# The output bias of three attentions as a third product on TensorE instead of a gated add on GpSimd

**Profiler page.** How to read it: one execution, slowest core, us unless ns; L and a number is a source line. 1 busy time by engine, 2 the same in 40 slices (tenths; PEclk the granted TensorE clock), 3 DMA queues, 4 the chain that set the end, 5 groups by cost and what they waited for, 6 DMA issues and landing times.

```text
span 2351.6 us, 39168 instructions
## 1 busy us (share of the span) xinstructions
PE 2090.6 (89%) x15625; PEld 1528.2 (65%) x15625; DVE 1243.2 (53%) x2705; ACT 736.7 (31%) x1465; POOL 508.7 (22%) x737
## 2 busy tenths in 40 slices
PE   6898799867989999985897899988999999998887
PEld 3455688733559999963553355567876777775587
DVE  3565122256784222235566977757743545455587
ACT  3432121133421111123333333412224443332563
POOL 2321200064433200036221332310000000000365
PEclk9998899978998999987899999999999999998889
DMA  2003677410105399931100111394300000000000
GB/s 95 2 2 108 255 292 278 167 34 14 42 10 199 123 324 342 327 121 41 37 2 21 70 72 54 117 331 179 108 19 1 1 1 1 1 20 1 1 17 21
DMA packets 63995, 226.35 MB, mean 96 GB/s; under 512 B 13876, under 2 KB 38980, under 8 KB 48840
## 3 DMA queue, kind: packets, MB, share of 16 engines
q1 hardware_dynamic: 59208, 211.27, 25.1%
q0 software_dynamic: 4608, 12.59, 1.6%
HBM read 182.40 MB, written 41.43 MB: 95 GB/s over the span
## 4 chain that ended last, share of the span: by engine, by line
PE 78%; DVE 10%; issue 4%; POOL 4%; ACT 3%; DMA 2%; SPq 0%; DVEq 0%; POOLq 0%; ACTq 0%
PE bank L1239 14%; PE bank L1253 7%; PE bank L868 5%; PE bank L1785 5%; PE bank L1843 5%; PE bank L449 4%; PE bank L472 4%; PE bank L1732 4%; PE bank L137 3%; PE bank L409 3%; PE bank L926 3%; PE bank L936 3%; PE bank L861 2%; PE bank L445 2%; PE bank L483 2%
## 5 line engine op out<-in xcount | busy, mean ns | idle before, releaser
L1239 PE MATMUL bank<-block_T,expert_w 128*128 128x128 f32 (+1 forms) x2352 | 279.2, 277 | 1.6 <-issue 1.6
L1239 PEld LDWEIGHTS bank<-block_T,expert_w 128*128 128x128 f32 (+1 forms) x2352 | 270.6, 188 | 14.1 <-issue 9.3
L1441 DVE TENSOR_TENSOR hidden<-silu,bank 128x256 f32<-128x256 f32 x202 | 78.5, 389 | 282.3 <-ACT silu L1329 282.3
L154 POOL TENSOR_SCALAR ln_var_eps<-ln_mean_var 128x1 f32<-128x1 f32 x128 | 31.3, 245 | 861.9 <-DVE ln_mean_var L149 861.6
L1329 ACT ACTIVATE silu<-bank 128x256 f32<-128x256 f32 x202 | 72.3, 358 | 402.6 <-PE bank L1239 401.2
L137 PE MATMUL bank<-identity,x_normed 128*128 128x128 f32 x256 | 57.8, 314 | 115.7 <-DVE x_normed L162 105.9
L182 DVE SCALAR_TENSOR_TENSOR x_residual<-bank,gates,x_residual 128x256 f32<-128x256 f32 x80 | 38.7, 484 | 229.5 <-PE bank L483 111.8
L597 DVE TENSOR_REDUCE row_max<-bank 128x4 bf16<-128x512 f32 x192 | 123.1, 683 | 58.8 <-PE bank L431 58.2
L1525 POOL DMA_INDIRECT gathered<-sorted_y,pos_int x48 | 48.7, 1015 | 475.6 <-DMA sorted_y<-block_out 464.0
L1253 PE MATMUL bank<-expert_w,hidden 128*128 128x256 f32 (+1 forms) x588 | 141.6, 383 | 0.0
L137 PEld LDWEIGHTS bank<-identity,x_normed 128*128 128x128 f32 x256 | 32.7, 154 | 152.1 <-issue 107.9
(11 more groups left out here) (280 smaller groups left out, 4120.7 us busy)
## 6 DMA issues: line engine op xcount, KB each, us to landing
expert_w<-in_L_experts SPq DMA_DIRECT2D x39, 1536.0 KB, 9.0
expert_w<-in_L_experts SPq DMA_DIRECT2D x23, 2176.0 KB, 8.7
combine_exp_rows<-slot_logits SPq DMA_DIRECT2D x16, 1024.0 KB, 3.9
expert_w<-in_expert_w SPq DMA_DIRECT2D x11, 1024.0 KB, 8.3
dispatch<-combine_exp_rows SPq DMA_DIRECT2D x10, 1024.0 KB, 4.9
block_rows<-sorted_x SPq DMA_DIRECT2D x62, 128.0 KB, 8.5
sorted_y<-block_out SPq DMA_DIRECT2D x62, 128.0 KB, 8.8
slot_logits<-combine_exp_rows SPq DMA_DIRECT2D x6, 1024.0 KB, 4.8
```

The costliest lines, as they stand in the source:

```text
L1239: mm = t.matmul(c.banks[o][0:m, at:at + P], w[:, col:col + m], x_in[:, k, :], start=k == 0, stop=k == KD - 1)
L1441: v.tensor_tensor(self.hid[s % 2][0:m, gr[0]:gr[0] + len(gr), :], self.silu[number % 2][0:m, 0:size].rearrange("p (c t) -> p c t", t=P), c ...
```

**Timings so far.**

| | before |
|---|---|
| median of 3 runs | 2356.72 us |
| profiled execution, its time | 2353.06 us |
| profiled execution, its span | 2351.6 us |
| TensorE (PE) busy | 2090.6 us (89%) |
| VectorE (DVE) busy | 1243.2 us (53%) |
| ScalarE (ACT) busy | 736.7 us (31%) |
| GpSimd (POOL) busy | 508.7 us (22%) |
| mean granted clock of TensorE | 0.942 |
| VectorE idle until the output products (L483) | 111.8 us, 45 times |
| VectorE idle until GpSimd's add of the bias (L738) | 10.8 us, 2 times |

**Task.**

```python
x = x + jnp.tanh(g_xattn[0]) * _L0_xattn_ref(_layernorm(x, axis=-1), ctx_1024, ctx_1024, ...)
x = x + jnp.tanh(g_ffn[0]) * _L0_ffn_ref(_layernorm(x, axis=-1), ...)
...
def _L2_xattn_ref(query, key, value, Wq, bq, Wk, bk, Wv, bv, Wo, bo):
    ...
    Q = proj(query, Wq, bq)
    K = proj(key, Wk, bk)
    V = proj(value, Wv, bv)
    scores = jnp.einsum('bhqd,bhkd->bhqk', Q, K) / np.sqrt(dk).astype(jnp.float32)
    attn = jax.nn.softmax(scores, axis=-1)
    out = jnp.einsum('bhqk,bhkd->bhqd', attn, V)
    out = out.transpose(0, 2, 1, 3).reshape(B, -1, D)
    return jnp.einsum('bsd,ed->bse', out, Wo) + bo
```

**Change tried.** GpSimd's add of the bias, the scaling of the bias by the gate on VectorE, and the signals for both go. The bias is kept as one row instead of a copy on all 128 partitions. The output projection of a tile gets a third product into the same bank: a row of ones (1 x 128) times the row of the bias (1 x 256). The gate is then applied to the sum by the update that was there before.

```diff
--- before.py
+++ after.py
@@ -85,7 +85,6 @@
         pair = lambda name: [self.named(f"{name}_of_{which}") for which in ("attention", "mixture")]
         self.ln_var, self.ln_rstd = pair("ln_variance"), pair("ln_rstd")
         self.xn_ready, self.xn_turned, self.xnT_ready = pair("x_normed"), pair("x_normed_turned"), pair("x_normed_T")
-        self.x_gated = self.named("x_with_output_bias")
 
     def named(self, name, unit=1):
 
@@ -302,13 +301,13 @@
         if earlier:
             c.at = earlier.lasting_end
             self.wq, self.wk, self.wv, self.wo = earlier.wq, earlier.wk, earlier.wv, earlier.wo
-            self.bq, self.bk, self.bv, self.gbo, self.bq4 = earlier.bq, earlier.bk, earlier.bv, earlier.gbo, earlier.bq4
+            self.bq, self.bk, self.bv, self.bo, self.bq4 = earlier.bq, earlier.bk, earlier.bv, earlier.bo, earlier.bq4
             self.ones2, self.kT, self.v2, self.kb = earlier.ones2, earlier.kT, earlier.v2, earlier.kb
         else:
             self.wq, self.wk, self.wv = t("wq", [P, KD, D]), t("wk", [P, KD, D]), t("wv", [P, KD, D])
             self.wo = t("wo", [P, KD, D])
             self.bq, self.bk = t("bq", [P, KD]), t("bk", [P, KD])
-            self.bv, self.gbo = t("bv", [P, D]), t("gated_bo", [P, D])
+            self.bv, self.bo = t("bv", [P, D]), t("bo_row", [1, D])
             self.bq4 = t("bq_of_one_head", [P, KD, 4])
             self.ones2 = t("ones_of_two_heads", [P, 2, 32])
             self.kT = [t("keys_T", [P, KD, self.tok]) for _ in range(2)]
@@ -340,7 +339,6 @@
         self.shifted, self.exped = sig("scores_less_max"), sig("probabilities")
         self.weighed, self.o_kept = sig("values_weighed"), sig("attention_normed")
         self.o_projected = sig("attention_projected")
-        self.gbo_set = sig("gated_output_bias")
         if mask:
             self.pair_loaded = [sig(f"pair_loaded{i}", 16) for i in range(2)]
             self.pair_biased = sig("pair_bias")
@@ -480,8 +478,8 @@
         i = c.turn((self.layer, "out", b))
         t.wait_ge(*self.o_kept.at(b + 1))
         for x in range(KD):
-            mm = t.matmul(c.banks[i][:, 0:D], self.o_col[b % 2][:, x, :], self.wo[:, x, :], start=x == 0, stop=x == KD - 1)
-        mm.then_inc(*self.o_projected.up())
+            t.matmul(c.banks[i][:, 0:D], self.o_col[b % 2][:, x, :], self.wo[:, x, :], start=x == 0, stop=False)
+        t.matmul(c.banks[i][:, 0:D], c.ones[0:1, 0:P], self.bo, start=False, stop=True).then_inc(*self.o_projected.up())
         c.freed[i] = c.of_tile(c.ln_var, self.s + 1, b)
 
     def carry_pe(self, g):
@@ -627,7 +625,6 @@
         c, v = self.c, self.c.nc.vector
         i = c.turn_bank[self.layer, "out", b]
         v.wait_ge(*self.o_projected.at(b + 1))
-        v.wait_ge(*c.x_gated.at(self.layer * B + b + 1))
         c.update(b, c.banks[i][:, 0:D], self.layer)
         v.wait_ge(*c.vstep.now())
         c.ln_stats(self.s + 1, b)
@@ -637,7 +634,6 @@
         v.wait_ge(*self.weights_loaded.at(4))
         for m in range(KD):
             v.tensor_scalar(self.bq4[:, m, :], c.sixteens, self.bq[:, m:m + 1], None, ALU.mult).then_inc(*self.set_up.up())
-        v.tensor_scalar(self.gbo, self.gbo, c.gates[:, self.layer:self.layer + 1], None, ALU.mult).then_inc(*self.gbo_set.up())
 
     def carry_dve(self, g):
         if g:
@@ -731,12 +727,7 @@
             for k in self.tail_steps(u):
                 self.tail.tail_pool(k, self.group, B)
             if u >= 4 and u % 2 == 0 and u // 2 - 2 < B:
-                b = u // 2 - 2
-                g.wait_ge(*c.of_tile(c.xn_ready, self.s, b))
-                if b == 0:
-                    g.wait_ge(*self.gbo_set.at(1))
-                g.tensor_tensor(c.x[:, b, :], c.x[:, b, :], self.gbo, ALU.add).then_inc(*c.x_gated.up())
-                c.ln_power(self.s + 1, b)
+                c.ln_power(self.s + 1, u // 2 - 2)
             for x in self.behind[u]:
                 self.pool_project(x)
 
@@ -761,13 +752,12 @@
         q.dma_start(self.wv, d[pre + "Wv"]).then_inc(*self.v_loaded.up())
         q.dma_start(self.bv, d[pre + "bv"].to_broadcast([P, D])).then_inc(*self.v_loaded.up())
         q.dma_start(self.wo, d[pre + "Wo"]).then_inc(*self.weights_loaded.up())
-        q.dma_start(self.gbo, d[pre + "bo"].to_broadcast([P, D])).then_inc(*self.weights_loaded.up())
+        q.dma_start(self.bo, d[pre + "bo"]).then_inc(*self.weights_loaded.up())
 
     def carry_sp(self, front):
 
         q = self.c.nc.sync
         q.wait_ge(*front.o_projected.at(B))
-        q.wait_ge(*self.c.x_gated.at((front.layer + 1) * B))
         self.sp_weights()
 
     def sp(self):
```

**After the run.** New time over old: 1.0126, so slower.

The changed kernel takes 2387.49 us (median of 4 runs, 2384.56 to 2390.05), against 2356.57 us for the kernel before in the same comparison. The ratio is 1.0126, with a 95% interval of 1.0106 to 1.0146: 31 us slower. Every executed time of the changed kernel lies above the predicted range.

What follows compares the result with a forecast made beforehand. TensorE was taken to set the pace in the first three attentions. 2356.7 us plus 14 for the third products, minus 7 and 1 for removed waits, gave about 2362.5, predicted as 2362 us, range 2351 to 2372.

Steps and rivals of the forecast that it cites:

- Where the adds stood: On GpSimd, 48 adds of 0.72 us, mostly off the path because each ends before the output product that VectorE awaits.
- The wait of 7 us: Attention 2, tile 0: VectorE waited 6.73 us for the add behind GpSimd's gathers, then TensorE 7.34 us; 7 us counted back.
- The other wait: One more wait of VectorE for GpSimd's add, about 4 us in the profile, of which 1 us was counted back.
- the size of the product: On TensorE, the third product as two more passes, about 0.43 us a tile, 20.6 us over 48 tiles.
- The share absorbed: 30% of the third products' 20.6 us falls into TensorE's idle gaps, leaving a cost of about 14 us.
- The 100 us stretch of attention 2: Steady stretch with TensorE busy 89.55 of 100 us, about 10 us idle, with some 14 tiles.
- the slower case: Third products cost 21 us unabsorbed and a wait merely moves to the gathers, giving 2375 us.

**Why the prediction was wrong.**

**The cause.** The changed kernel took 2387.49 us against 2356.57, 31 us more, above the predicted range of 2351 to 2372 us. TensorE sets the pace in these attentions, and the third product is what costs: with GpSimd's add kept and the product added, the kernel took 2394.72 us against 2358.59, 36 us more (26 to 46 by the interval). About 26 us of this, an estimate from the spacing of the tiles, are the product's own time with the two changes of shape around it. The other 10 us are what is left over; the runs' clocks account for about 8 of them, as shown below. Taking GpSimd's add away gives back 7 us. The sum, +29, agrees with the measured +31 within its interval (+25 to +34 us).

**Where the adds stood: right.** The prediction said that 48 adds of 0.72 us on GpSimd were nearly all off the path, and that one wait would come back, 7 us with 1 us of another. With neither add nor product the kernel took 2350.40 us against 2358.59, 0.28% less, about 7 us; against the kernel with both, the changed one is 7.2 us faster. The wait of 7 us, which the prediction placed at tile 0 of attention 2, is that of tile 1, whose product began at 1109.27 us and whose update waited until 1114.78 us. The other wait, 4.10 us, is at tile 1 of attention 0. With neither add nor product the stretches of those two attentions were 6.9 and 1.9 us shorter, where the prediction had 7 and 1.

**The failed step: the size of the product.** The prediction took the third product as two more passes at the spacing of the first two products, 0.43 us a tile, and let 30% of it vanish in gaps, 14 us in all. The share absorbed was near: 12 tiles of 48 hid all but 0.06 us behind ScalarE's keys. The price was not. In nearly all other tiles at full clock the next TensorE work came 0.72 us later. The starts of the passes in the trace show the parts: passes of 128 rows are 0.216 us apart; from the last pass of 128 rows to the first of one row it is 0.309 us, between the two passes of one row 0.320 us, and to the next work 0.305 us. So 0.93 us stand where one step of 0.22 us stood.

With the third product padded to 128 rows (127 of them zero) the same tile paid 0.43 us, exactly what the prediction had assumed, and the kernel took 2366.68 us against 2358.59, inside the predicted range. So the assumption fails at the single row. With 64 rows it paid 0.72 us again. Over tiles 4 to 14 of attention 0, where the clock is full in all four, the kernel before needs 94.53 us, that with 128 rows 97.56, that with 64 rows 100.16 and that with one row 100.14. That is 0.30 or 0.56 us a tile, the three tiles that hide the product among them; attention 1 pays 0.49 us a tile with one row (62.51 us from tile 4 to 9 instead of 60.05). Taken over all 48 tiles, which is an estimate, 32 x 0.56 + 16 x 0.49 is 26 us with one row, and 48 x 0.30 is 14.5 us with 128.

In attention 1 not all of this is TensorE's own. GpSimd makes the mask there only after VectorE has updated x, and the update now waits for the third product. In tiles 4, 7 and 8 of attention 1, which hide the product, TensorE waits 0.18 us for the mask where it did not wait before, and they cost 0.4 us each all the same. The prediction had no term for the later update.

The Trainium skill, TensorEngine Tiling (Array Packing), section Key Properties, says that changing the tiling mode, not merely the tile, drains TensorE. Its configurations, listed in section Available Configurations, have 128, 64 or 32 rows; whether a product of fewer rows by itself is such a change, neither section says. The trace agrees with a drain at 1 and at 64 rows among products of 128: 0.09 us more on either side, 0.10 us more between the two passes, and a weight load that is not hidden. The Trainium skill, TensorE: Matmul & The Clock Gate, section Why this matters for your kernels, says that a lone product of K=32 (32 rows) takes as long as one of K=128. The trace agrees that one row saves nothing, but among products of 128 rows it was dearer, 0.72 against 0.43 us.

This could have been read before. In tile 10 of attention 2 the output product follows products of 64 rows (L449), and the trace of before has its first two passes 0.320 us apart and the next ones 0.216: the same 0.10 us more behind a change of rows. Its four passes are given 1.13 us. The prediction read tile 8, whose output product follows products of 128 rows (L409): all its passes are 0.216 us apart, and the four are given 1.03 us.

Two smaller slips change little. The 100 us stretch of attention 2 has twelve output products, not some 14. And the slower case, 2356.7 + 21 with nothing back, comes to about 2378 us and not 2375; either lies above the range that the prediction then gave.

**The step left out: the clock.** The prediction had no term for it. TensorE's granted clock is either full or half, so a run's time at half clock is 2 x (1 - mean clock) x span. The profiled run before has 273 us of it (2 x (1 - 0.942) x 2351.6), the one after 306; the growth lies in attentions 0 and 1, whose windows read 0.97 and 0.94 before and 0.94 and 0.90 after. But 0.942 is the highest clock that the kernel before was granted in any run on record. The clocks of all runs give a smaller step:

| kernel | runs | time | at half clock, mean (lowest to highest) |
|---|---|---|---|
| before | 19 | 2358.59 us | 286 us (272 to 302) |
| neither add nor product | 10 | 2350.40 us | 276 us (257 to 292) |
| product padded to 128 rows | 10 | 2366.68 us | 270 us (264 to 280) |
| product padded to 64 rows | 4 | 2378.40 us | 283 us (275 to 295) |
| changed kernel, one row | 4 | 2387.49 us | 301 us (296 to 306) |
| add kept and product of one row added | 4 | 2394.72 us | 308 us (306 to 312) |

The 19 runs of the unchanged kernel also price it. The four at a clock of 0.942 took 2352.3 us on average, the two at 0.936 took 2363.9: 11.6 us for 30 us more at half clock, about 0.4 us for each. The 21 us more with add and product together are then worth about 8 us, and the changed kernel's 14 us about 6. These are estimates.

One such stretch, in attention 1, from the windows of the kernel after (PE busy is the first number behind the length, the clock stands after POOL):

```profile
676.00:679.50 3.50, 3.50 (x28) 1.63 (x26) 2.35 (x5) 0.38 (x1) 1.02 (x3) 1.00 0.00 0
679.50:683.00 3.50, 1.28 (x34) 0.81 (x32) 3.15 (x4) 1.22 (x2) 2.77 (x8) 1.00 0.01 2
683.00:686.40 3.40, 3.33 (x20) 1.76 (x22) 2.25 (x5) 0.00 (x0) 0.00 (x0) 0.50 0.22 53
686.40:690.00 3.60, 3.60 (x45) 2.08 (x42) 1.49 (x3) 1.23 (x2) 0.00 (x0) 1.00 0.00 0
```

TensorE was busy for 1.28 of 3.50 us, because it waited for GpSimd's mask, and then worked at half clock. The same wait of the same tile stands in the kernel before, whose clock stayed full:

```profile
655.50:659.00 3.50, 2.52 (x44) 1.39 (x41) 3.21 (x7) 1.22 (x2) 2.75 (x8) 1.00 0.02 5
659.00:662.40 3.40, 1.94 (x21) 1.10 (x22) 3.19 (x5) 0.01 (x1) 1.72 (x4) 1.00 0.14 37
```

TensorE's row behind that wait reads, in the two timelines, before

```profile
660.46 0.59 PE L426 MATMUL bank<-bias_qk,identity_bf 128*128 128x512 bf16 x2 [2.44 <-POOL bias_kq L700]
```

and after

```profile
683.07 1.01 PE L424 MATMUL bank<-bias_qk,identity_bf 128*128 128x512 bf16 x2 [2.29 <-POOL bias_kq L696]
```

The wait did not grow (2.44 and 2.29 us); the product behind it took 1.01 instead of 0.59 us. From tile 9 to tile 10 here, before is 10.54 us and after 12.63, 2.1 us more, where a tile of attention 1 with full clock costs 0.4 to 0.6 us more. So this stretch of 3.4 us at half clock costs about 1.5 us, again some 0.4 us for each.

**What stays open.** At the same spacing of TensorE's work in the steady tiles, 64 rows took 2378.40 us and one row 2387.49. The 18 us between their times at half clock are worth about 7 of these 9 us at 0.4 us each, so the clock is the likely path, but no run held it fixed. Why the clock is granted less with one row, and why attention 1 gets less of it with 128 rows too (0.91 in the one profile, against 0.94 before), these runs don't settle. Nor do the estimates account for everything: against the kernel with neither add nor product, the one with 128 rows took 16.3 us more, where the tiles give 14.5 us and 6 us less at half clock should have taken off 2, so some 4 us have no cause here. A kernel that signals VectorE before the third product, or that makes the mask before `ln_power`, was not tried, so the price of the later update is not known by itself.

**What to carry to other kernels.**

Where TensorE sets the pace, moving work to it from an engine with idle time can be a loss, however small the work looks: here 35 us of GpSimd's time were worth 7 us, and the 96 passes that replaced them cost 36. Price a small product by its place in the stream, by the starts of the passes on both sides of a change of rows, and not by its operands; if a bias row must be multiplied in among products of 128 rows, padding it with zero rows to 128 was 21 us cheaper over 48 tiles than one row, though still 8 us slower than the kernel before. Follow the signal too: what waited for the first product now waits for the last, as GpSimd's mask did in attention 1. And ask of every delay in a stretch with short waits whether it brings TensorE a lower clock: read the granted clock of the stage before and after, since the same wait can be followed by full clock in one and by half clock in the other. Take that from the clocks of several runs: one profile of each kernel showed 33 us more at half clock, the means of the runs 14 us.

**What the hardware showed that I had not expected.**

- A product of one row is dearer than one of 128 rows among products of 128: 0.72 against 0.43 us for two f32 passes of 256 columns. A product of 64 rows costs what one row costs.
- Two kernels whose steady tiles are spaced alike (100.14 and 100.16 us for ten tiles) differ by 9 us over the run, with 283 and 301 us at half clock in the mean of four runs each, ratios 1.0126 (1.0106 to 1.0146) and 1.0066 (1.0047 to 1.0085).
- The third product of one row raised the mean time at half clock by 21 us beside the kept add (286 to 308 us), though it made TensorE busier; with 128 rows it did not raise it (270 us).
- One kernel unchanged was granted mean clocks of 0.936 to 0.942 in 19 runs, and its time went with them, from about 2364 to about 2352 us.
